# Value products of four heads per visit, one visit per key tile, with the fillers and the tile tables of the drain moved

## The edit

A visit now takes four heads and one key tile: the four column groups are four heads, and the moving operand holds both softmax types, 512 columns for the first key tile and 2 x 128 for the second. The probabilities of the first key tile lie in a ring of three pairs, those of the second in a ring of four that takes half of the down weights' place, so that this half is loaded in the drain. Visits of the first key tile are at steps 5, 9, 13 and 1 of the next iteration, those of the second at 7, 10, 14 and 2. The first softmax's outputs are copied plain and the second's with the scale. The inverse root's square moves from VectorE to ScalarE, statistics from step 4 to step 2. The fillers are written one iteration earlier, and for four late batches instead of three; the tables of the late tiles are split in three, two parts of which come after parts of tile 8.

```diff
-LATE = 3
+LATE = 4
...
-NEWTON = 5
+NEWTON = 4
...
-        probs = sb("probs", [P, 2, 3, BANK])
+        probs = sb("probs", [P, 3, 2, BANK])
...
+        second_keys = wd[:, NE * FF // 2:NE * FF].rearrange("p (r k) -> p r k", r=4)
+
+        def prob_bank(b, g, k):
+            return probs[:, (b.n * PAIRS + g) % 3, k, :] if k < 2 else second_keys[:, g % 4, :]
...
                 wait(sp, pv_done, LAST.plus(-1))
                 for c in range(0, RING // 2):
                     load_rows(sp, Tile(None, c))
+                sp.wait_ge(tables, 1)
+                for e in range(NE):
+                    start = sp.value_load(endi[0:1, e:e + 1], min_val=0, max_val=NE * REGION - AHEAD * P)
+                    sp.dma_start(rows_sorted[bass.ds(start, AHEAD * P), :].rearrange("(m p) r -> p m r", p=P),
+                                 fill[:].unsqueeze(1).to_broadcast([P, AHEAD, RW])).then_inc(filled, 16)
             if i.c == NB:
 
                 wait(sp, pv_done, LAST)
+                sp.dma_start(second_keys, down_w[:, NE * FF // 2:NE * FF].rearrange("p (r k) -> p r k", r=4)
+                             ).then_inc(wd_loaded, 16)
                 for c in range(RING // 2, RING):
                     load_rows(sp, Tile(None, c))
...
             if part == 1 and t_active(jd):
                 if jd.static and jd.c == 0:
                     wait(pe, ot_ready, LAST)
+                    pe.wait_ge(wd_loaded, 16)
...
+        def first_tiles(dve):
             for e in range(1, NE):
-                step(V.tensor_tensor(first[:, e:e + 1], first[:, e:e + 1], first[:, e - 1:e], ALU.add))
+                table_step(dve, nc.vector.tensor_tensor(first[:, e:e + 1], first[:, e:e + 1], first[:, e - 1:e], ALU.add))
+
+        def tile_tables(dve):
...
             def body(j):
                 for part in range(3):
                     tile_dve(dve, j, part)
+                    if j.static and j.c == IN_DRAIN and part == 0:
+                        first_tiles(dve)
+                    if j.static and j.c == IN_DRAIN and part == 2:
+                        tile_tables(dve)
...
             def body(i):
-                if i.c == NB:
-                    sp.wait_ge(tables, 1)
-                    for e in range(NE):
-                        start = sp.value_load(endi[0:1, e:e + 1], min_val=0, max_val=NE * REGION - AHEAD * P)
-                        sp.dma_start(rows_sorted[bass.ds(start, AHEAD * P), :].rearrange("(m p) r -> p m r", p=P),
-                                     fill[:].unsqueeze(1).to_broadcast([P, AHEAD, RW])).then_inc(filled, 16)
...
-            def outputs(b, g):
-
-                if g == 0:
+            def outputs(b, q, keys):
+
+                if q == 0 and keys == 0:
                     wait(pe, v_ready, b)
-                wait(pe, masked, b, 3 * (g + 1))
-                if g % 2 == 0:
-
-                    wait(pe, ot_ready, b, g // 2) if g else wait(pe, ot_ready, b.plus(-1))
-                for tile in range(NT):
-                    n = SEQ if tile == 0 else P
-                    for j in range(4):
-                        src = (probs[:, g % 2, j // 2, (j % 2) * SEQ:(j % 2 + 1) * SEQ] if tile == 0
-                               else probs[:, g % 2, 2, j * P:(j + 1) * P])
-                        m = nc.tensor.matmul(p_out[32 * j:32 * j + 32, g % 2, SEQ - n:SEQ],
-                                             v[:, b.par, tile, 2 * g + j // 2, :], src,
-                                             start=(tile == 0), stop=(tile == 1))
+                wait(pe, masked, b, 6 * q + 5 + keys)
+                if keys == 0:
+
+                    wait(pe, ot_ready, b, q) if q else wait(pe, ot_ready, b.plus(-1))
+                for j in range(4):
+                    g, to = 2 * q + j // 2, p_out[32 * j:32 * j + 32]
+                    if keys == 0:
+                        m = nc.tensor.matmul(to, v[:, b.par, 0, 4 * q + j, :], prob_bank(b, g, j % 2), start=True, stop=False)
+                    else:
+                        m = nc.tensor.matmul(to[:, :, P:SEQ], v[:, b.par, 1, 4 * q + j, :],
+                                             prob_bank(b, g, 2)[:, (j % 2) * SEQ:(j % 2 + 1) * SEQ].rearrange("p (t k) -> p t k", t=2),
+                                             start=False, stop=True)
                 m.then_inc(pv_done.sem, 1)
...
-                    if s % 2:
-                        g = s // 2 - 1
-                        if g >= 0 and active(b2):
-                            outputs(b2, g)
-                        if g < 0 and active(bC):
-                            outputs(bC, g + PAIRS)
+                    if s in (5, 9, 13) and active(b2):
+                        outputs(b2, (s - 5) // 4, 0)
+                    if s in (7, 10, 14) and active(b2):
+                        outputs(b2, (7, 10, 14).index(s), 1)
+                    if s in (1, 2) and active(bC):
+                        outputs(bC, QUADS - 1, s - 1)
...
-                    if s == 11 and active(b2):
+                    if s == 12 and active(b2):
                         outputs_to_rows(i, b2, 0, 0, 0, 5)
...
                 wait(act, pv_done, b, 2 * (q + 1))
                 wait(act, ot_ps, b.plus(-1), 2 * (q // 2 + 1))
-                for k in range(2):
-                    g = 2 * q + k
-                    m = nc.scalar.activation(ot[:, q // 2, 2 * (q % 2) + k, :], p_out[:, k, :], ACT.Copy,
-                                             scale=out_scale[:, g:g + 1])
-                m.then_inc(ot_ready.sem, 1)
+                nc.scalar.copy(ot[:, q // 2, 2 * (q % 2), :], p_out[:, 0, :])
+                nc.scalar.activation(ot[:, q // 2, 2 * (q % 2) + 1, :], p_out[:, 1, :], ACT.Copy,
+                                     scale=out_scale[:, q:q + 1]).then_inc(ot_ready.sem, 1)
...
                 if k == 0:
-                    wait(act, pv_done, b, g - 1) if g >= 2 else wait(act, pv_done, b.plus(-1), PAIRS - 1 + g)
-                nc.scalar.activation(probs[:, g % 2, k, :], p_exp[:, k, :], ACT.Exp, scale=SCALE).then_inc(exp_done.sem, 1)
+                    wait(act, pv_done, b, 2 * ((g - 3) // 2) + 1) if g >= 3 else wait(act, pv_done, b.plus(-1), 2 * ((g + 5) // 2) + 1)
+                if k == 2:
+                    wait(act, pv_done, b, 2 * ((g - 4) // 2) + 2) if g >= 4 else wait(act, pv_done, b.plus(-1), 2 * ((g + 4) // 2) + 2)
+                nc.scalar.activation(prob_bank(b, g, k), p_exp[:, k, :], ACT.Exp, scale=SCALE).then_inc(exp_done.sem, 1)
...
-                    if s == 4 and active(bL):
+                    if s == 2 and active(bL):
                         wait_half(dve, x_loaded[bL.par], bL)
                         settle(dve)
                         statistics(bL, 0, stats1)
```

More of the change, by code:

```diff
@@ L59 @@
 PAIRS = NH // 2
+QUADS = NH // 4
 NBANKS = 3 * PAIRS
@@ L160, in adaln_block @@
         neg_lam = sb("neg_lam", [P, NH])
-        out_scale = sb("out_scale", [P, PAIRS])
+        out_scale = sb("out_scale", [P, QUADS])
         ct = sb("ct", [P, NB])
@@ L188, in adaln_block @@
         rec = sb("rec", [P, 2 * HU])
-        on2 = sb("on2", [P, NT, NH, 2, 2 * DH])
+        on2 = sb("on2", [P, NT, 2, 2 * HU, 2 * DH])
         o = sb("o", [P, NT * NH, 2 * DH])
@@ L261, in adaln_block @@
         ffn_w_loaded = sem("ffn_w_loaded")
+        wd_loaded = sem("wd_loaded")
         setup_v = sem("setup_v")
@@ L303, in adaln_block @@
         root_ready = sem("root_ready")
+        square_ready = sem("square_ready")
         on_ready = ev("on_ready")
@@ L406, in adaln_block @@
         table_view = kt_view[:, 2 * BANK:2 * BANK + (FFN_TILES - EARLY) * (NE + 1)]
-        rows_out = probs[:, 0].rearrange("p b k -> p (b k)").rearrange("p (r t k) -> p r t k", r=RING, t=2)
+        rows_out = (probs[:].rearrange("p a b k -> p (a b k)")[:, 0:RING * FT]
+                    .rearrange("p (r t k) -> p r t k", r=RING, t=2))
         p_gate = p_exp[:, 0:2, :]
@@ L579, in early_pe @@
             if at[0].c < 0:
-                pe.wait_ge(ffn_w_loaded, 16 * 3 * WEIGHT_PARTS)
+                pe.wait_ge(ffn_w_loaded, 16 * (3 * WEIGHT_PARTS - 2))
                 pe.wait_ge(early_tables, EARLY_STEPS)
@@ L640, in early_act @@
             if at[0].c < 0:
-                act.wait_ge(ffn_w_loaded, 16 * 3 * WEIGHT_PARTS)
+                act.wait_ge(ffn_w_loaded, 16 * (3 * WEIGHT_PARTS - 2))
                 act.wait_ge(early_tables, EARLY_STEPS)
@@ L695, in make_early_tables, with table_step, tiles_of_experts @@
             assert count[0] == EARLY_STEPS, count
-        def make_tables(dve):
+        table_count = [1]
+        def table_step(dve, ins):
+            table_count[0] += 1
+            ins.then_inc(tables, 1)
+            dve.wait_ge(tables, table_count[0])
+        def tiles_of_experts(dve):
             V = nc.vector
-            count = [1]
             def step(ins):
-                count[0] += 1
-                ins.then_inc(tables, 1)
-                dve.wait_ge(tables, count[0])
```

(55 more changed lines are left out.)

## What the kernel has to compute

```python
mod = (_silu(c) @ wmod).reshape(32, 6, 1, -1)
h = _layernorm(x) * (1 + ca) + sa
# attention
A1 = jnp.einsum('bhqd,bhkd->bhqk', Q1, K1) * scaling
A2 = jnp.einsum('bhqd,bhkd->bhqk', Q2, K2) * scaling
attn = softmax(causal(A1)) - lam * softmax(causal(A2))
O = jnp.einsum('bhqk,bhkd->bhqd', attn, V)
O = O / jnp.sqrt(jnp.mean(O * O, -1, keepdims=True) + EPS) * rms_scale * (1.0 - LAMBDA_INIT)
x = x + ga * (O @ W_o.T)
# experts
h = _layernorm(x) * (1 + cb) + sb
topv, topi = jax.lax.top_k(h @ router_w.T + router_b, 2)
gates = softmax(topv)
x = x + gb * sum over e of (silu(h @ gate_w[e].T) * (h @ up_w[e].T)) @ down_w[e].T * w[e]
```

## Where the time went without the edit

| | before |
|---|---|
| median of 3 runs | 1423.19 us (1422.32 to 1424.56) |
| profiled execution, its own time | 1421.28 us |
| its span in the trace | 1419.5 us |
| TensorE products busy | 1317.1 us (93%), 13806 records |
| TensorE weight loads | 1067.1 us (75%), 13807 records |
| VectorE | 1106.8 us (78%) |
| ScalarE | 974.3 us (69%) |
| GpSimd | 848.5 us (60%) |
| mean granted TensorE clock | 0.977 |

### Profiler output for the unedited kernel

One profiled execution on the slowest core, in us unless ns is written; L12 is line 12 of the kernel. 1 busy time (PEld: TensorE's weight loads), 2 busy tenths in 40 slices (PEclk: granted clock), 3 DMA queues, 4 the chain that ended last, 5 costly groups with the idle time before them and its releaser, 6 DMA issues. The chain is left out here.

```text
span 1419.5 us, 41284 instructions
## 1 busy us (share of the span) xinstructions
PE 1317.1 (93%) x13806; PEld 1067.1 (75%) x13807; DVE 1106.8 (78%) x2847; ACT 974.3 (69%) x2042; POOL 848.5 (60%) x1254
## 2 busy tenths in 40 slices
PE   2899999999999999999999999997698999999984
PEld 1577777777777777777777777775688999999973
DVE  5878788888888888888888888887577666666647
ACT  2477777787787877878778787776574555556540
POOL 3255677677676776767767677665374344344346
PEclk9999999999999999999999999999899999999995
DMA  5445445454454644444444444331922121121119
GB/s 139 119 108 142 124 130 141 125 148 132 129 144 124 152 109 118 121 112 126 109 116 119 117 121 111 102 88 39 147 56 55 51 54 51 50 55 52 52 42 340
DMA packets 168969, 155.14 MB, mean 109 GB/s; under 512 B 20387, under 2 KB 146217, under 8 KB 168788
## 3 DMA queue, kind: packets, MB, share of 16 engines
q1 hardware_dynamic: 148168, 124.53, 34.0%
q0 software_dynamic: 8640, 16.93, 3.9%
q10 hardware_dynamic: 11984, 11.42, 2.9%
HBM read 87.64 MB, written 66.07 MB: 108 GB/s over the span
## 5 line engine op out<-in xcount | busy, mean ns | idle before, releaser
L1186 ACT ACTIVATE probs<-p_exp 128x512 f32<-128x512 f32 x768 | 448.0, 603 | 134.4 <-PE p_exp L1006 117.5
L1640 POOL TENSOR_SCALAR_AFFINE_SELECT probs<-probs 128x256 f32<-128x256 f32 (+1 forms) x768 | 366.8, 486 | 278.1 <-ACT probs L1186 264.8
L1395 DVE TENSOR_REDUCE mx<-p_max 128x2 f32<-128x512 f32 x512 | 351.0, 687 | 135.9 <-PE p_max L980 134.8
L807 POOL DMA_INDIRECT pair_out<-probs,v x142 | 142.3, 1002 | 204.4 <-ACT probs L632 176.4
L1029 PE MATMUL p_out<-probs,v 128*32 128x256 f32 (+1 forms) x4096 | 220.2, 332 | 11.0 <-POOL probs L1640 3.1
L978 PE MATMUL p_max<-kt,qt 96*128 96x256 bf16 x1024 | 197.7, 274 | 22.4 <-DVE probs L1373 11.3
L1006 PE MATMUL p_exp<-qt,kt 100*128 100x256 bf16 x1024 | 195.3, 272 | 0.0
L1029 PEld LDWEIGHTS p_out<-probs,v 128*32 128x32 f32 x4096 | 112.3, 109 | 81.6 <-POOL probs L1640 20.4
L1398 DVE TENSOR_REDUCE mx<-p_max 128x4 f32<-128x512 f32 x256 | 172.7, 675 | 0.6 <-PE p_max L989 0.5
L1650 POOL DMA_INDIRECT rows_sorted<-h,idx x128 | 134.9, 1054 | 35.8 <-issue 19.3
L621 ACT ACTIVATE ot<-p_exp 128x512 f32<-128x512 f32 x142 | 84.9, 598 | 93.1 <-PE p_exp L535 88.9
(11 more groups left out here) (190 smaller groups left out, 2783.8 us busy)
## 6 DMA issues: line engine op xcount, KB each, us to landing
qt<-q_parts SPq DMA_DIRECT2D x64, 384.0 KB
q_parts<-part_h SPq DMA_DIRECT2D x96, 128.0 KB, 2.0
kt<-k_parts SPq DMA_DIRECT2D x128, 96.0 KB
v<-rows_sorted SPq DMA_DIRECT2D x71, 130.0 KB, 2.2
q_parts<-part_m SPq DMA_DIRECT2D x64, 128.0 KB, 2.0
kt<-k_parts SPq DMA_DIRECT2D x128, 64.0 KB
kt<-pair_out SPq DMA_DIRECT2D x16, 512.0 KB, 8.5
mods<-mod_rows SPq DMA_DIRECT2D x32, 192.0 KB
```

The costliest lines, as they stand in the source:

```text
L807: nc.gpsimd.indirect_dma_start(pair_out, bass.IndirectOffsetOnAxis(rows_in[j.slot][:, t, DIM:DIM + 1].bitcast(U32), 0), rows_out[:, j.slot ...
L1186: nc.scalar.activation(probs[:, g % 2, k, :], p_exp[:, k, :], ACT.Exp, scale=SCALE).then_inc(exp_done.sem, 1)
L1395: m = V.reduce_max(mx[:, w, 1, :, h8:h8 + 1].rearrange("p t o -> p (t o)"), p_max[:, bank, :].rearrange("p (t k) -> p t k", t=2), AX.X, ne ...
L1640: G.affine_select(out=blocks, in_=blocks, compare_op=ALU.is_ge, fill=zero, base=0, pattern=[[0, 2 if k < 2 else 4], [1, P]], channel_multi ...
```

## A guess before measuring

The prediction took TensorE to bound the attention stage. From 1423 us it took 3 us for less waiting and 3 us net in the drain, and added 2 us for fillers and late down weights: 1419 us, range 1407 to 1430.

## Timing with the edit

Slower: a run takes 5.3% more time than it did.

The changed kernel took 1499.3 us (median of 4 runs, 1495.17 to 1499.5) against 1423.8 us for the kernel before on the same chip: slower by the factor 1.0527, with a 95% interval of 1.0514 to 1.0539. The forecast was 1419 us, 1407 to 1430.

A forecast was written before the change was run, and what follows sets the result against it.

The forecast's parts named there:

- That TensorE bounds the stage: Attention stage: TensorE sets the pace, busy 59.02 of 60 us, so only what it does or waits for counts.
- That the new products cost the same: Attention visits: same streamed columns, halved weight loads were hidden; two visits take 1.5 to 1.6 us per four heads, as before.
- That waiting would shrink by 3 us: Attention: masks wanted three steps or more after scores; about 5 us idle goes, part becomes waiting for VectorE: -3 us.
- That the drain would give 3 and cost 2 us: Drain: sums and tables move behind ready products, net -3 us; larger fillers and half the down weights behind them, +2 us.
- The named way to the slower side: Down weights arrive only near 1020 us, holding work from 1009 us; visits cost 0.1 us more per batch: 1430 us.

The follow-up runs named there:

- the drain's part alone: Kernel before with fillers one iteration earlier for four late batches and late tiles' tables split around tile 8; down weights loaded early, visits unchanged: 1422.62 us, 1.0019.

## Review

### Why the prediction was wrong

**The main cause of the measured outcome.** The change moved TensorE's visits to other steps and left the work that they wait for behind other work in ScalarE's queue. TensorE then waited 2.66 us in each attention iteration where it had waited 0.19: 0.79 and 0.71 us for ScalarE's copies of a quad's outputs, 0.84 us for the normalised input, and 0.32 us for VectorE. That is 32.14 us an iteration instead of 29.65. Over 27 iterations it makes 70.6 of the 78.1 us by which the span grew; 3.2 of these 70.6 come from two iterations in which TensorE's granted clock fell to 0.50 (1.2 GHz) right behind one of the waits. With nothing but two copies put ahead of the exponentials the kernel took 1448.8 us instead of 1499.3, and with the normalised input ahead as well 1431.3 us, where the kernel before took 1419.7 us on that chip.

**That TensorE bounds the stage: right.** It was busy 59.02 of 60 us before. That is also why the change could hurt so much: its waits grew by 2.47 us an iteration, and the iteration by 2.49.

**That the new products cost the same: right.** The forecast was 1.5 to 1.6 us for four heads; the two visits take 0.88 to 1.00 and 0.57 us, 1.45 to 1.57 together. TensorE's iteration without its listed waits is 29.46 us before, 29.48 after, 29.43 with the copies ahead and 29.45 with the normalised input ahead too; with delays too short to be listed, the iterations agree to about 0.3 us. Half the weight loads and products (1024 instead of 2048 each; a 32-bit one shows as two records) changed no more than that. The loads ran under the products: they began together, and the eight load records of a visit are over after 0.16 us, where its products take 1.06. The Trainium skill, "TensorE: Matmul & The Clock Gate", Part 3 on packing small matmuls, says that products placed in different tiles of the array run at the same time. The trace agrees: eight records of a visit, 603 ns each on average, take 1.06 us together.

**That waiting would shrink by 3 us: this step failed.** It looked only at the masks, and took the later visits for a gain in slack. The small waits for masks did go (1.2 us of idle time ahead of the old visits in 200 us, and none for masks now), but 2.47 us of other waits in every iteration took their place. The forecast did not walk through what the other engines do at the new steps. Three questions point at what it missed:

- *When is the single accumulator free again?* Both key tiles of four heads fill it. Before, the copies stood at steps 6, 10, 14 and 2, each behind one exponential, and one of them ended at 522.54, 0.23 us ahead of the visit that needed it at 522.77; those at steps 6 and 10 had 0.15 us. After, one stands at step 11 behind two exponentials, and one at step 0 behind a chain from step 15 on: exponential, `xn`, `h`, exponential, `ht`, copy. The old margins were to be read off the trace, and one more exponential ahead of a copy takes 0.6 us.
- *What did a visit hide where it stood?* The visit at step 15 covered the writing of the normalised input, `xn` (523.38 to 524.28, used at 524.42). Without it TensorE gets to the transposes earlier and waits 0.84 us; with `xn` ahead of the exponentials it did not. At step 3, too, an old visit of 0.67 us stood ahead of the products that now wait 0.32 us for VectorE. That this visit had hidden the wait is read from the two timelines; no run put a visit back there.
- *What do readers of the outputs need?* The output transposes moved from step 11 to 12, but their copy from behind one exponential to behind two: 0.79 us.

**That the drain would give 3 and cost 2 us: the sizes were off, and small beside the rest.** From the last scores for the maximum to the end, the kernel took 4.6 us more. The forecast had the first down product wait a little for the late weights; it waited 14.14 us, where 8.16 us of waiting for rows had been before. The sums and tables did leave the path, but with the drain's part alone (no late weights) the kernel took 1422.6 us against 1419.7. GpSimd waited 19.04 us for the fillers, which four late batches make it need one iteration earlier, and the last routing ended 3.6 us later. The forecast looked at the transfer's readers on TensorE and forgot this one. The tables themselves came back as a wait of 1.43 us beside tile 8, so that this part cost 1.6 us from the last scores to the end, where the forecast had it gain.

**The named way to the slower side** had the wrong mechanism: late weights, and 0.1 us a batch for the new places of the visits. Late weights came true, almost to the time named: it had them near 1020 us in the old kernel's time, and the first down product started 55.8 us after the last scores, which is 1021 there. By the difference of two traces they cost some 3 us at the most: from the last scores to the end it was 458.8 us with them and 455.8 with the drain's part alone, and this holds waits for copies too. The places of the visits cost 2.5 us a batch instead of 0.1, and through waits instead of through the visits.

**Why the queue's order matters so much.** In these traces ScalarE takes its pieces one by one in the order of the program: its copy at 521.22 was held by nothing but the exponentials ahead of it, since its visit had ended by 519.3. The Trainium skill, "PSUM — Partial Sum Buffer", section "Engine vs sequencer instructions", says the same: ScalarE, VectorE and GpSimd work strictly first in, first out, and TensorE's products start in program order. By that rule TensorE at 521.3 could not take up the scores that it issued at 522.56 while the transposes waited; the trace shows it idle for those 0.79 us.

**What stays open.** With the two moves on ScalarE the kernel was still 0.78% above the kernel before; its 27 iterations took 9.0 us more, nearly all of it the wait of 0.32 us for VectorE in each, and from the last scores to the end it took 457.8 us against 454.2. That second part was not taken apart. With the visits one step earlier the kernel took 1482.0 us: a scatter of 0.97 us on GpSimd ahead of a mask made TensorE wait 1.15 us in an iteration of 31.77 us. Why the clock fell in two iterations of the changed kernel, and not in others with the same waits nor beside the wait of 1.15 us just named, is not known. The cost of the late down weights by themselves was not measured.

### What to carry to other kernels

In a software pipeline whose bounding engine is busy nearly all the time (here 59.02 of 60 us), price a move by walking each engine's order of work around the new place: what stands ahead of the piece that is waited for, and what the moved piece used to hide. The trace of the kernel before has the margins (here 0.15 to 0.23 us between a copy's end and the visit that needs it). After the change, take one period, subtract the waits and compare the rests: if they are nearly equal, the new instructions are not at fault, and the order of a few pieces on an idle-enough engine is the first thing to try.

### What the runs showed of the hardware that was not expected

Halving the weight loads and products of 32 columns, at equal streamed columns, changed TensorE's time without waits by no more than about 0.3 us in 29.5 us an iteration. Waits of at most 0.84 us, most of them for an engine that is 65% busy over the kernel, added up to 5% of the time, because they recur in each of some 30 iterations. And in 2 of 27 iterations TensorE's granted clock fell to 0.50 for some 3 us right behind such waits, at 1.6 us each; the kernels of the experiments show no such fall in these iterations.
